# Item projection as one phase ahead of the first group, with nine low parts on GpSimd and eleven on VectorE

## What was changed

All twenty blocks are projected before the first tile of group 0. The item features are loaded in nine loads, of 1, 1, 1, 1, 2, 4, 4, 4 and 2 blocks (256 KB a block), into six buffers of their own and into the last two of the five `adj` buffers, which hold four blocks each; the loads of `adj` tiles 3 and 4 of group 0 wait for the projections that read those. The first `adj` tile is loaded, in two halves, ahead of the last item load, and the other tiles behind it. ScalarE copies the high parts of blocks 0 to 16, with the two high halves of `adj` tile 0 after blocks 11 and 13, and those of blocks 17 to 19 after tiles 5, 7 and 9. VectorE adds the bias of all twenty blocks, with the two low halves of `adj` tile 0 after blocks 13 and 15. GpSimd makes the low parts of blocks 0 to 8; VectorE makes those of 9 to 19, one after each of tiles 4 to 14. The opening matmuls on TensorE are seven in place of five, and read a tile that VectorE sets in place of the identity. The left-over items get a buffer of their own.

```diff
 ADJ_RING = 5
 PART_RING = 4
-ITEM_RING = 4
 H_PS_RING = 4
-LEAD = 4
-WARM = 5
+WARM = 7
+OWN_SLOTS = 6
+GUEST_FROM = 3
+GUESTS = (ADJ_RING - GUEST_FROM) * PER_TILE
+ITEM_SLOTS = OWN_SLOTS + GUESTS
+ITEM_LOADS = ((0, 1), (1, 2), (2, 3), (3, 4), (4, 6), (6, 10), (10, 14), (14, 18), (18, 20))
+HALVES_BEFORE = 8
+HIGH_HALF_AFTER = (11, 13)
+LOW_HALF_AFTER = (13, 15)
+EARLY_BLOCKS = 17
+LATE_BLOCK_AFTER = {5: 17, 7: 18, 9: 19}
+POOL_LOWS = 9
+LOW_BLOCKS_FROM = 4
...
-        items = sb("items", [P, ITEM_RING, PER_TILE * P])
+        items = sb("items", [P, OWN_SLOTS, PER_TILE * P])
+        warm = sb("warm", [P, P])
         w_all = sb("w_all", [P, 2 * HID + 2])
...
-        items_tail = items[:, LAST % ITEM_RING, LAST_FULL * P:LAST_FULL * P + P]
+        items_tail = sb("items_tail", [P, P])
...
+        def item_tiles(t, cols):
+            at = t % ITEM_SLOTS
+            if at < OWN_SLOTS:
+                return items[:, :, :].rearrange("p s n -> p (s n)")[:, at * PER_TILE * P:at * PER_TILE * P + cols]
+            slot, at = divmod(at - OWN_SLOTS, PER_TILE)
+            return adj[:, GUEST_FROM + slot].rearrange("p c u -> p (c u)")[:, at * WIDE:at * WIDE + cols]
+        def item_load(t):
+            return [a <= t < b for a, b in ITEM_LOADS].index(True)
         ...
-            def load_items(t):
-                if t >= ITEM_RING:
-                    sp.wait_ge(h_product, t - ITEM_RING + 1)
-                n = full_chunks(t) * P
-                sp.dma_start(items[:, t % ITEM_RING, 0:n],
-                             item_t[:, t * PER_TILE * P:t * PER_TILE * P + n]).then_inc(item_landed[t % ITEM_RING], 16)
+            def load_items(n):
+                a, b = ITEM_LOADS[n]
+                if b > ITEM_SLOTS:
+                    sp.wait_ge(h_product, b - ITEM_SLOTS)
+                cols = min(b * PER_TILE, FULL) * P - a * PER_TILE * P
+                sp.dma_start(item_tiles(a, cols), item_t[:, a * PER_TILE * P:a * PER_TILE * P + cols]).then_inc(
+                    item_landed[n], 16)
             ...
+                elif t >= GUEST_FROM:
+                    sp.wait_ge(h_product, OWN_SLOTS + (t - GUEST_FROM + 1) * PER_TILE)
                 ...
-            for t in range(LEAD):
-                load_items(t)
-            load_first_halves()
-            load_items(LEAD)
-            load_adj(0, 1)
-            load_items(LEAD + 1)
-            for t in range(2, TILES):
-                if t + LEAD < TILES:
-                    load_items(t + LEAD)
-                if t + LEAD == LAST:
-                    load_items_tail()
+            for n in range(len(ITEM_LOADS)):
+                if n == HALVES_BEFORE:
+                    load_first_half(0)
+                    load_first_half(1)
+                load_items(n)
+            load_items_tail()
+            for t in range(1, TILES):
                 if t == LOAD_X_AT:
                     load_x(0)
                 load_adj(0, t)
...
             def warm_up():
+                pe.wait_ge(warm_ready, 1)
+                for b in range(WARM):
+                    nc.tensor.matmul(z_ps[:, b % BLOCKS, :], warm[:, :], warm[:, :], start=True, stop=True)
+            def spread_bias():
                 pe.wait_ge(ident_ready, 1)
-                for b in range(WARM):
-                    nc.tensor.matmul(z_ps[:, b % BLOCKS, :], ident[:, :], ident[:, :], start=True, stop=True)
-            def spread_bias():
                 pe.wait_ge(weights_landed, 16)
                 nc.tensor.matmul(bias_ps[:, :], b_item.to_broadcast([P, P]), ident[:, :],
                                  start=True, stop=True).then_inc(bias_spread, 1)
-                pe.wait_ge(item_landed[t % ITEM_RING], 16 * (t // ITEM_RING + 1))
+                pe.wait_ge(item_landed[item_load(t)], 16)
...
             warm_up()
             spread_bias()
-            for t in range(LEAD):
+            for t in range(TILES):
                 project_items(t)
             for t in range(TILES):
-                if t >= 1 and t + LEAD - 1 < TILES:
-                    project_items(t + LEAD - 1)
                 if t == LAST:
                     pe.wait_ge(w_lo_made, 1)
                     pe.wait_ge(h_pack_made, 1)
-                pe.wait_ge(h_lo_made, t + 1)
+                if t < POOL_LOWS:
+                    pe.wait_ge(h_lo_made, t + 1)
+                else:
+                    pe.wait_ge(h_lo_made_dve, t + 1 - POOL_LOWS)
                 tile_product(0, t, 0)
...
             act.dma_start(w_all[:, :], weights).then_inc(weights_landed, 16)
-            for t in range(LEAD - 1):
+            for t in range(EARLY_BLOCKS):
                 split_h(t)
-            split_hi_half(0)
-            split_hi_half(1)
+                if t in HIGH_HALF_AFTER:
+                    split_hi_half(HIGH_HALF_AFTER.index(t))
             for t in range(1, TILES):
                 if t == LAST:
                     act.wait_ge(weights_landed, 16)
                     nc.scalar.copy(h_hi[:, USER, :], w_user).then_inc(w_hi_made, 1)
                 split_hi(0, t)
-                if t + LEAD - 2 < TILES:
-                    split_h(t + LEAD - 2)
+                if t in LATE_BLOCK_AFTER:
+                    split_h(LATE_BLOCK_AFTER[t])
...
+            nc.gpsimd.memset(items_tail[:, :], 0.0).then_inc(items_tail_zeroed, 1)
+            for t in range(POOL_LOWS):
                 n = full_chunks(t)
                 k = t * PER_TILE
-                if t == LAST - LEAD:
-                    pool.wait_ge(h_product, LAST - ITEM_RING + 1)
-                    nc.gpsimd.memset(items_tail, 0.0).then_inc(items_tail_zeroed, 1)
                 pool.wait_ge(h_hi_made, t + 1)
                 nc.gpsimd.tensor_tensor(h_lo[:, k:k + n, :], h_full[:, k:k + n, :],
                                         h_hi[:, k:k + n, :].bitcast(F32), ALU.subtract).then_inc(h_lo_made, 1)
             again = slice(PACK_HI_AGAIN, PACK_HI_AGAIN + TAIL)
-            pool.wait_ge(h_lo_made, TILES)
+            pool.wait_ge(h_lo_made, POOL_LOWS)
+            pool.wait_ge(h_hi_made, TILES)
...
+            def split_h_lo(t):
+                n = full_chunks(t)
+                k = t * PER_TILE
+                dve.wait_ge(h_hi_made, t + 1)
+                nc.vector.tensor_tensor(h_lo[:, k:k + n, :], h_full[:, k:k + n, :],
+                                        h_hi[:, k:k + n, :].bitcast(F32), ALU.subtract).then_inc(h_lo_made_dve, 1)
...
+            nc.vector.memset(warm[:, :], 1.0).then_inc(warm_ready, 1)
             nc.vector.memset(tail_in[:, :], 0.0).then_inc(tail_in_zeroed, 1)
             nc.vector.memset(eps[:, :], EPS).then_inc(pads_ready, 1)
             dve.wait_ge(bias_spread, 1)
             nc.vector.tensor_copy(bias_item[:, :], bias_ps[:, :]).then_inc(bias_ready, 1)
             dve.wait_ge(bias_ready, 1)
-            for t in range(LEAD):
+            for t in range(TILES):
                 add_item_bias(t)
-            split_lo_half(0)
-            split_lo_half(1)
+                if t in LOW_HALF_AFTER:
+                    split_lo_half(LOW_HALF_AFTER.index(t))
             for t in range(1, TILES):
                 split_lo(0, t)
-                if t + LEAD - 1 < TILES:
-                    add_item_bias(t + LEAD - 1)
+                if t >= LOW_BLOCKS_FROM and POOL_LOWS + t - LOW_BLOCKS_FROM < TILES:
+                    split_h_lo(POOL_LOWS + t - LOW_BLOCKS_FROM)
```

More of the change, by code:

```diff
@@ L187, in gnn_kernel @@
         half_landed = sem("half_landed")
-        item_landed = [sem(f"item_landed{i}") for i in range(ITEM_RING)]
+        item_landed = [sem(f"item_landed{i}") for i in range(len(ITEM_LOADS))]
         items_tail_landed = sem("items_tail_landed")
@@ L206, in gnn_kernel @@
         h_lo_made = sem("h_lo_made")
+        h_lo_made_dve = sem("h_lo_made_dve")
         h_pack_made = sem("h_pack_made")
@@ L228, in gnn_kernel @@
         out_ready = sem("out_ready")
+        warm_ready = sem("warm_ready")
+        def item_tiles(t, cols):
[6 more added lines that the diff above has]
+            return [a <= t < b for a, b in ITEM_LOADS].index(True)
         block = ctx.enter_context(nc.Block())
@@ L259, in load_adj, with load_first_half @@
                              full_rows[:, t * PER_TILE:t * PER_TILE + n, :]).then_inc(adj_landed[t % ADJ_RING], 16)
-            def load_first_halves():
-                for (a, b), landed in zip(HALVES, (half_landed, adj_landed[0])):
-                    sp.dma_start(adj[:, 0, a:b, :], adj_t[0, :, a:b, :]).then_inc(landed, 16)
+            def load_first_half(half):
+                a, b = HALVES[half]
+                sp.dma_start(adj[:, 0, a:b, :], adj_t[0, :, a:b, :]).then_inc(adj_landed[0] if half else half_landed, 16)
             def load_x(g):
@@ L331, in project_items @@
                 for c in range(n):
-                    mm = nc.tensor.matmul(h_ps[t % H_PS_RING][:, c, :], items[:, t % ITEM_RING, c * P:c * P + P],
```

(9 more changed lines are left out.)

## The computation

```python
def reference(x, adj, item_feat, W_item, b_item, W_user, b_user):
    h = item_feat @ W_item.T + b_item            # 10000 x 128
    b = x @ W_user.T + b_user                    # 10000 x 128
    z = x + relu(adj @ h + b)                    # adj: 10000 x 10000, float32
    return layernorm(z, axis=-1, eps=1e-5)
```

## Baseline

| | before |
|---|---|
| time, median of 3 | 1098.11 us (1097.47 to 1099.38) |
| the profiled execution's own time | 1098.09 us |
| its span | 1096.1 us |
| TensorE matmul busy | 1083.7 us, 99% |
| TensorE weight load busy | 901.3 us, 82% |
| VectorE busy | 959.0 us, 87% |
| ScalarE busy | 841.7 us, 77% |
| GpSimd busy | 133.6 us, 12% |
| mean HBM rate | 380 GB/s |

### Its profile

How to read it: one execution, slowest core, us unless ns; L and a number is a source line. 1 busy time by engine, 2 the same in 40 slices (tenths; PEclk the granted TensorE clock), 3 DMA queues, 4 the chain that set the end, 5 groups by cost and what they waited for, 6 DMA issues and landing times.

```text
span 1096.1 us, 14905 instructions
## 1 busy us (share of the span) xinstructions
PE 1083.7 (99%) x4933; PEld 901.3 (82%) x4933; DVE 959.0 (87%) x607; ACT 841.7 (77%) x831; POOL 133.6 (12%) x67
## 2 busy tenths in 40 slices
PE   8999999999999999999999999999999999999997
PEld 7878888888888888888888888888888888888886
DVE  6789898989898989898989898989898989898986
ACT  5678877777787878787878787878787877778775
POOL 5780101000000000000000000000000000000000
PEclk9999999999999999999999999999999999999999
DMA  9999999999999999999999999999999999999985
GB/s 348 366 350 416 360 421 357 419 356 421 361 423 359 424 361 423 352 423 361 423 358 423 363 423 361 423 364 422 354 423 364 421 361 421 360 422 367 417 280 174
DMA packets 76325, 417.16 MB, mean 381 GB/s; under 512 B 8784, under 2 KB 19328, under 8 KB 30224
## 3 DMA queue, kind: packets, MB, share of 16 engines
q1 hardware_dynamic: 76160, 416.75, 96.7%
q10 hardware_dynamic: 144, 0.13, 0.0%
HBM read 411.67 MB, written 5.18 MB: 380 GB/s over the span
## 4 chain that ended last, share of the span: by engine, by line
issue 26%; PE 24%; ACT 20%; DVE 17%; DMA 11%; DVEq 1%; ACTq 1%; POOL 0%; SPq 0%
ACT adj_hi L409 16%; DMA adj<-adj_t 10%; DVE adj_lo L598 10%; PE acc L354 8%; PE acc L348 8%; PE acc L349 8%; ACT gathered L440 2%; DVE items L618 1%; ACT minus_mean L448 1%; DVE part L629 1%; DVE part L624 1%; PE h_ps L332 1%; ACT items L431 1%; DVE items L611 1%; DVE adj_lo L593 1%
## 5 line engine op out<-in xcount | busy, mean ns | idle before, releaser
L598 DVE TENSOR_TENSOR adj_lo<-adj,adj_hi 128x2048 fp32r<-128x2048 f32 (+2 forms) x399 | 869.0, 2195 | 123.6 <-ACT adj_hi L409 120.9
L409 ACT CAST adj_hi<-adj 128x2048 fp32r<-128x2048 f32 (+2 forms) x399 | 720.9, 1829 | 128.6 <-DMA adj<-adj_t 119.1
L348 PE MATMUL acc<-adj_hi,h_hi 128*128 128x512 f32 (+1 forms) x1580 | 608.1, 386 | 2.3 <-ACT adj_hi L415 1.3
L349 PE MATMUL acc<-adj_hi,h_lo 128*128 128x512 f32 (+1 forms) x1580 | 605.9, 385 | 0.0
L354 PE MATMUL acc<-adj_lo,h_hi 128*128 128x512 f32 (+1 forms) x1580 | 420.8, 386 | 1.8 <-DVE adj_lo L605 1.0
L348 PEld LDWEIGHTS acc<-adj_hi,h_hi 128*128 128x128 f32 x1580 | 297.3, 188 | 61.5 <-POOL h_lo L541 1.5
L354 PEld LDWEIGHTS acc<-adj_lo,h_hi 128*128 128x128 f32 x1580 | 293.0, 188 | 63.5 <-DVE adj_lo L598 4.1
L349 PEld LDWEIGHTS acc<-adj_hi,h_lo 128*128 128x128 f32 x1580 | 297.1, 188 | 58.1
L557 POOL TENSOR_TENSOR items<-items,minus_mean 128x512 f32<-128x512 f32 x19 | 37.8, 1990 | 591.4 <-ACT minus_mean L448 591.4
L561 POOL TENSOR_TENSOR items<-items,rstd_all 128x512 f32<-128x512 f32 x19 | 37.6, 1980 | 337.5 <-ACT rstd_all L469 337.5
L440 ACT COPY gathered<-part 32x16 f32<-32x16 f32 x152 | 30.8, 203 | 38.9 <-DVE part L624 19.6
(11 more groups left out here) (45 smaller groups left out, 138.7 us busy)
## 6 DMA issues: line engine op xcount, KB each, us to landing
adj<-adj_t SPq DMA_DIRECT2D x360, 1024.0 KB, 7.7
adj<-adj_t SPq DMA_DIRECT2D x21, 512.0 KB, 5.3
adj<-adj_narrow SPq DMA_DIRECT2D x19, 544.0 KB, 5.2
items<-item_t SPq DMA_DIRECT2D x19, 256.0 KB, 4.9
xg<-x_t SPq DMA_DIRECT2D x19, 256.0 KB, 5.6
out<-items SPq DMA_DIRECT2D x19, 256.0 KB, 2.3
tail_in<-adj_tail SPq DMA_DIRECT2D x57, 32.0 KB, 4.5
adj<-adj_narrow SPq DMA_DIRECT2D x1, 272.0 KB, 3.2
```

Source lines behind the costliest of these rows:

```text
L348: nc.tensor.matmul(into, h_hi[:, k, :], adj_hi[:, s, c, 0:u], start=(k == 0), stop=False)
L349: nc.tensor.matmul(into, h_lo[:, k, :], adj_hi[:, s, c, 0:u], start=False, stop=False)
L409: nc.scalar.copy(adj_hi[:, s, start:, 0:u], adj[:, a, start:, 0:u]).then_inc(hi_made, 1)
L598: nc.vector.tensor_tensor(adj_lo[:, s, start:, 0:u], adj[:, a, start:, 0:u], adj_hi[:, s, start:, 0:u].bitcast(F32), ALU.subtract).then_in ...
```

## Measured

Change in run time: -0.5%.

The changed kernel took 1093.35 us (median of 5, 1091.29 to 1093.97) against 1098.13 us before (median of 5, 1097.47 to 1100.28): the ratio is 0.995, with a 95% interval from 0.9935 to 0.9966. The forecast was 1095.0 us in a range of 1092.8 to 1098.4 us. The side was right; the gain was 4.8 us where 3.1 us was forecast.

The account below looks back on a forecast made before the run. TensorE was taken to set the time: 5.2 us won ahead of the end of group 0, less about 2 us of waits for VectorE, left 3.1 us gained, giving 1095.0 us, range 1092.8 to 1098.4 us.

Parts of the forecast that it names:

- TensorE bounds the kernel: Whole kernel: from about 15 us on TensorE hardly idles; the 238 matmuls of a full group cost about 53.6 us.
- the change acts only ahead of the end of group 0: Start to 83.79 us: only this stretch changes; the gain is carried unchanged to the end.
- TensorE's early losses: TensorE, 5 to 15 us: idle time and low clock go, so group 0 ends at 78.6 us, 5.2 us earlier.
- The list of what could be won: TensorE: 1.0 us idle from 5 to 10 us, 1.3 us idle from 10 to 15 us, 1.5 us of low clock.
- the start would slip by 0.2 us: Projection start on TensorE: two extra opening matmuls delay it from 4.93 to about 5.15 us.
- VectorE gives part of it back: Tiles 4 to 14: VectorE needs 3.0 us against TensorE's 2.7; 3.3 us deficit, 1.3 us lead, about 2 us of waits.

## Review

### Why the prediction was right on the side and short on the size

The prediction forecast 1095.0 us, 3.1 us faster; the time was 1093.35 us, 4.8 us faster. The main cause of the measured outcome is that TensorE works through the projection and group 0 almost without a wait, and no longer falls to the lower clock ahead of the first tile, where the granted clock was 0.70 from 10 to 15 us and is 1.00 now. Its matmul of the left-over items, near the end of group 0 and called the mark here, comes 5.7 us earlier, at 76.19 us in place of 81.88 us, and most later groups run at the same 53.95 us. This needs both halves of the change. With the phase but all low parts on GpSimd the mark was 80.78 us and the time 1096.28 us; with the interleaved projection but eleven low parts on VectorE it was 81.18 us and 1098.11 us, against 1098.83 us for the kernel before in those runs. The phase itself has parts that were not tried apart: the two extra opening matmuls, the order of the loads, and the extra buffers.

- That TensorE bounds the kernel, and that the change acts only ahead of the end of group 0, held: a steady group takes 53.95 us in both traces.
- That TensorE's early losses go was right, and their size nearly so: 5.2 us were forecast, 5.7 us came. In part that was luck, as two errors cancelled. The projection was to end at 25.0 us and ended at 23.7 us, since its matmuls mostly start 0.112 us apart and not 0.127 us. Group 0 was to take 53.6 us after it and took 54.3 us, to 78.0 us. The list of what could be won, 1.0, 1.3 and 1.5 us, adds up to 3.8 us and was short: the trace shows 4.5 us lost up to 15.8 us, and 1.2 us more net of the changed kernel's own early losses.
- That the start would slip by 0.2 us for the two extra opening matmuls missed: the projection began at 4.92 us in place of 4.93 us, as these matmuls also begin earlier (1.06 us in place of 1.53 us) and end as the weights land. In four more traces of kernels with the phase it began at 4.57 to 5.13 us.
- The step that failed is that "VectorE gives part of it back", priced at about 2 us. It gave back nothing. The prediction put 2.44 us and 0.67 us together to 3.0 us for a tile (they add up to 3.11 us). Those are durations, the first of them of a subtraction that began while GpSimd was at work. From start to start, in a stretch where no subtraction of GpSimd slows them, the two cost 2.20 and 0.61 us: 2.81 us for a tile against TensorE's 2.72 us, so ten tiles use up 0.9 us of a lead of 1.75 us at tile 4. With each extra subtraction done twice the tile took 3.41 us and the mark slipped by 5.9 us, 0.4 us of it from a later projection; these prices had said 5.3 us.
- What the step left out is the other side of the trade. The eleven low parts could not have stayed on GpSimd for free: with them there VectorE's subtraction went from 2.28 to 3.38 us, the mark fell back by 4.6 us, and the gain in the median time was 2.6 us in place of 4.8 us. The prediction took the move for a cost, and most of what the phase pays at the mark needs it.

The rows before the change held a sign of this. These are from the timelines of VectorE and GpSimd:

```profile
19.49 2.29 DVE L598 TENSOR_TENSOR adj_lo<-adj,adj_hi 128x2048 fp32r<-128x2048 f32 x1 [1.14 <-ACT adj_hi L409]
20.05 2.89 POOL L541 TENSOR_TENSOR h_lo<-h_full,h_hi 128x512 fp32r<-128x512 f32 x1 [1.14 <-ACT h_hi L424]
...
56.66 3.14 POOL L541 TENSOR_TENSOR h_lo<-h_full,h_hi 128x512 fp32r<-128x512 f32 x1 [0.17 <-ACT h_hi L424]
59.16 2.78 DVE L598 TENSOR_TENSOR adj_lo<-adj,adj_hi 128x2048 fp32r<-128x2048 f32 x1
```

The engine that began second was the slower one. At 19.49 us VectorE began first and took 2.29 us, as it does alone, while GpSimd, begun at 20.05 us, ended 1.16 us after VectorE, about the 1.24 us that it takes alone. At 59.16 us GpSimd was still at work, until 59.80 us, and VectorE took 2.78 us. Of VectorE's full subtractions for `adj` in group 0, nine lasted 2.29 us and the nine others 2.44 to 2.85 us. The Trainium skill says in GPSIMD Engine Reference, § 8 Key points, that GpSimd shares its SBUF interfaces with VectorE and contends with VectorE instructions that have two SBUF inputs. The traces agree: the subtractions have two SBUF inputs and slow down, and so does GpSimd (from 1.24 to 3.34 us with all low parts on it). While VectorE only added the bias, with one input from PSUM, GpSimd kept its 1.24 us.

Of the 5.7 us, 4.8 us reached the median of the first comparison. Between the profiled executions before and after, 1.8 us of the lead were lost again: 1.0 us in single groups at 54.2 to 54.7 us, and 0.8 us in the last two groups (89.34 us from the mark of the eighteenth group to that of the twentieth, 88.52 us before). The late single groups were others in a second execution of the same kernel. But all four traces with the phase and eleven low parts on VectorE have such groups (0.7 to 2.3 us in all up to the eighteenth), and the four others have at most 0.3 us, so they may be a price of the new order. The longer end came again in the second execution (89.17 us) and with the items in twenty loads (89.49 us), where the five other traces have 87.5 to 88.5 us. Neither cause was tried. The kernel before also varies more than 5 executions showed: its median was 1098.8 us and 1101.4 us in the two later series, and the gain is 0.5% by the first comparison and 0.8% by the second (1092.76 against 1101.35 us).

### What to carry to other kernels

Price an engine's load by the time from one start to the next in a stretch without waits, not by durations, and take them from rows in which no neighbour contends. Before moving work off an engine or leaving it there, ask what it does to the engines that contend with it: here work that looked free on an idle GpSimd cost the busy VectorE 1.1 us a tile. When a stage is packed tighter, idle time that used to hide such a cost is gone, so two halves of a change can be worth much more together than apart.

### What the runs showed of the hardware

- A GpSimd subtraction of 16 x 128 elements, issued at 46.4 us into a run of VectorE subtractions without a gap, lasted 26.12 us; before the change the same one lasted 2.39 us. It ended at 72.5 us, when VectorE had left that run (its next row starts at 72.23 us). With VectorE's low parts doubled it lasted 33.89 us and ended at 79.3 us, again as the run ended. TensorE needed its result only in the last tile, from 75.7 us, and another one behind it was ready at 73.4 us, so about 2.3 us more would have cost time. Yet with all low parts on GpSimd its subtractions of 128 x 512 elements kept going against such a run, at 3.34 us each, and the small one right behind them took 2.39 us. Why one gets through and the other does not was not tried.
- The first matmuls of the projection started 0.213 us apart in some executions and 0.112 us apart in others. In the changed kernel's two executions eight and none did so, in the three other kernels with the phase eight, four and none, and with fillers in the kernel before eleven. The granted clock reads 1.00 in those rows all the same, so the distance between starts has to be read. Eight such matmuls cost 0.8 us, more than the gain of some of the experiments at the mark.
- After 1.3 and 1.0 us of idle time the granted clock was 0.50 from 12 to 15 us before the change, the lower of the two levels (1.2 GHz). 512-column matmuls then started 0.42 us apart, against 0.23 us at 1.00. The Trainium skill, TensorE: Matmul & The Clock Gate, Part 1, gives 0.427 us from start to start for 512 columns at the lower level, and the trace agrees; for the full clock it gives 0.216 us, where the trace has 0.227 us (238 matmuls in 53.94 us), and the measurement decides.
